# Attention stage of a gated cross-attention and mixture-of-experts block: TensorE turns k and q in pairs, with output products in groups behind them

### What does this kernel compute?

```python
q = (hidden_states @ Wq + bq).reshape(b, s, NH, HD).transpose(0, 2, 1, 3)
k = (encoder_hidden_states @ Wk + bk).reshape(b, se, NKV, HD).transpose(0, 2, 1, 3)
v = (encoder_hidden_states @ Wv + bv).reshape(b, se, NKV, HD).transpose(0, 2, 1, 3)
...
q = _rmsnorm(q, qn_w)
k = _rmsnorm(k, kn_w)
scores = jnp.einsum('bhsd,bhed->bhse', q, k) * scale
...
out = jnp.einsum('bhse,bhed->bhsd', probs, v)
out = out.transpose(0, 2, 1, 3).reshape(b, s, NH * HD)
return out @ Wo
...
x = x + jnp.tanh(g_xattn[0]) * _L0_xattn_ref(_layernorm(x, axis=-1), ctx_2048, ...)
```

### Which lines change?

Turns 0 and 1 are issued one after the other, then output groups 0 and 1 of the tile before; then turns 2 and 3, output group 2, turn 4, the first half of the scores and output group 3. The waits inside `turn_qk`, `output_heads` and `scores` and all other engines' programs are as they were.

```diff
-                for g in range(NKV):
+                for half in range(2):
                     if has(t, 0):
-                        turn_qk(t, g)
-                    if g == 3 and has(t, 0):
+                        turn_qk(t, 2 * half)
+                        turn_qk(t, 2 * half + 1)
+                    if has(t, -1):
+                        output_heads(t - 1, 2 * half)
+                    if half == 1 and has(t, 0):
                         turn_qk(t, 4)
                         scores(t, 0)
                     if has(t, -1):
-                        output_heads(t - 1, g)
+                        output_heads(t - 1, 2 * half + 1)
```

### Where does the old version spend its time?

The page is one execution under the profiler, slowest core; times in us unless marked ns, Lnnn a source line. Parts: engine busy times, 40 slices in busy tenths (PEclk is TensorE's granted clock), DMA queues, the critical chain, the costliest instruction groups (busy, mean ns, idle before and its releaser), DMA issues. The chain is left out here.

```text
span 1264.7 us, 28486 instructions
## 1 busy us (share of the span) xinstructions
PE 1174.9 (93%) x8650; PEld 1045.7 (83%) x8651; DVE 875.3 (69%) x1749; ACT 685.9 (54%) x2423; POOL 685.4 (54%) x881
## 2 busy tenths in 40 slices
PE   4899999999999999999999999859999999999993
PEld 3698898888889888888888988748878889898883
DVE  5778878888887887888788788536544444444474
ACT  5656765765676576577567657322333355555220
POOL 4566776776676677667667766420676000000775
PEclk9799999999999999999999999769999999999996
DMA  7122223213212311321322231163576433333375
GB/s 260 40 72 80 56 62 103 55 55 92 73 55 71 94 55 55 104 61 55 82 83 55 57 100 48 51 195 125 188 229 215 138 117 115 115 107 109 98 248 188
DMA packets 109279, 131.54 MB, mean 104 GB/s; under 512 B 11177, under 2 KB 92466, under 8 KB 108850
## 3 DMA queue, kind: packets, MB, share of 16 engines
q1 hardware_dynamic: 94194, 103.62, 27.8%
q0 software_dynamic: 6144, 16.79, 4.0%
q10 hardware_dynamic: 8896, 10.55, 2.7%
HBM read 63.29 MB, written 50.86 MB: 90 GB/s over the span
## 5 line engine op out<-in xcount | busy, mean ns | idle before, releaser
L405 ACT ACTIVATE sq_junk<-qk 128x128 bf16<-128x128 f32 x640 | 188.5, 298 | 89.6 <-DVE qk L544 89.4
L1161 POOL DMA_INDIRECT ex_all<-sorted_y,slot x64 | 67.7, 1058 | 209.3 <-DMA sorted_y<-raw_p 190.1
L349 POOL TENSOR_TENSOR rnorm<-meansq,neg_half 128x4 f32<-128x4 f32 x160 | 161.7, 1011 | 12.5
L62 PE MATMUL yb<-wo_h,ot_h 128*128 128x256 f32 x512 | 155.3, 303 | 0.0
L331 POOL TENSOR_TENSOR probs<-probs,row_max 128x512 f32<-128x512 f32 x64 | 69.0, 1077 | 151.4 <-DVE row_max L571 151.4
L531 DVE TENSOR_TENSOR qt_l<-turn,qt_h 128x512 f16<-128x512 f32 x128 | 85.6, 689 | 90.5 <-ACT qt_h L492 90.3
L64 PE MATMUL yb<-wo_h,ot_l 128*128 128x256 f32 x512 | 145.1, 283 | 0.0
L63 PE MATMUL yb<-wo_l,ot_h 128*128 128x256 f32 x512 | 144.5, 282 | 0.0
L354 POOL TENSOR_TENSOR qk<-qk,rnorm 128x512 f32<-128x512 f32 x128 | 133.5, 1043 | 10.1
L405 ACT ACTIVATION_READ_ACCUMULATOR sq_junk<-qk 128x1 f32 x640 | 121.4, 190 | 0.0
L544 DVE TENSOR_TENSOR qk<-work,bias 128x512 f32<-128x512 f32 x160 | 106.1, 680 | 19.3 <-PE work L64 18.3
(11 more groups left out here) (218 smaller groups left out, 3830.2 us busy)
## 6 DMA issues: line engine op xcount, KB each, us to landing
v_other<-v_own SPq DMA_DIRECT2D x64, 256.0 KB, 3.7
sorted_x<-zeros SPq DMA_DIRECT2D x32, 288.0 KB, 3.0
raw_p<-sorted_x SPq DMA_DIRECT2D x36, 256.0 KB, 2.7
sorted_y<-raw_p SPq DMA_DIRECT2D x36, 256.0 KB, 2.2
xt<-in_x_dram SPq DMA_DIRECT2D x32, 128.0 KB, 2.1
ct<-in_ctx_dram SPq DMA_DIRECT2D x32, 128.0 KB, 2.2
xr<-in_x_dram SPq DMA_DIRECT2D x32, 128.0 KB, 2.8
x_scratch<-x SPq DMA_DIRECT2D x32, 128.0 KB, 3.1
```

Source lines behind the costliest of these rows:

```text
L62: eng.matmul(out, stat_hi, mov_hi, start=first, stop=False)
L349: pool.tensor_tensor(rnorm[:, s], meansq[:, s], neg_half[:, s], ALU.pow).then_inc(rn_ready, 1)
L405: ins_ = act.activation(sq_junk[:, col:col + HD], qk[:, col:col + HD], ACT.Square, scale=1.0 / QK_GAIN, accum_out=sumsq[:, 4 * j + h:4 * j ...
```

### How fast was the old version?

| | before |
|---|---|
| time, median of 3 runs | 1266.86 us (1266.26 to 1268.35) |
| span of the profiled execution | 1264.7 us |
| TensorE busy over the span | 1174.9 us (93%) |
| VectorE, ScalarE, GpSimd busy | 875.3, 685.9, 685.4 us |
| stretch 40 to 760 us (attention): TensorE busy | 701.48 of 720.00 us, granted clock 1.00 |
| same stretch: VectorE, ScalarE, GpSimd busy | 591.07, 460.98, 495.54 us |

### What was expected?

The prediction took the TensorE-VectorE loop per token tile as the bound: stall less saved switch, 0.38 us, counted as 0.3 to 0.4 us for about 30 tiles, adds 9 to 12 us; 1277 us expected, 1269 to 1282 us.

### Did it help?

New time over old: 1.011, so slower.

| | before | after |
|---|---|---|
| time, median of 4 runs | 1266.56 us (1263.74 to 1268.35) | 1280.20 us (1275.90 to 1280.70) |
| ratio after to before, 95% interval | | 1.011 (1.0093 to 1.0128) |
| span of the profiled execution | 1264.7 us | 1278.2 us |
| TensorE busy | 1174.9 us | 1177.7 us |
| one step of the attention stage, mean of 25 steps | 24.46 us | 24.94 us |

What follows compares the result with a forecast made beforehand.

Steps and rivals of the forecast that it cites:

- The wait of turn 1: TensorE, attention stage: turn 1 waits for VectorE's low-part subtraction to free its PSUM bank, standing still roughly 0.5 us per tile.
- The prediction's way to the other side: Subtraction half a microsecond earlier once tiles settle, no stall; 30 saved switches of 0.08 us give 1264.4 us; faster: chance 0.07.
- The loop: TensorE scores to VectorE's normalised rows and back, each token tile: a TensorE delay lengthens every tile; the 0.49 us wait absorbs nothing.
- The gain from fewer switches: First pair on TensorE: one switch from a turn to output products goes away, saving an estimated 0.08 us.
- The size of the delay: Turn 2 on TensorE starts at 405.22 instead of 404.84 us, 0.38 us later per tile.
- The second pair: Turn 3 goes ahead of output group 2 on TensorE: equal work up to the scores, no added delay counted.

### Why was the prediction right, and where its sum was off?

The main cause: with turns 0 and 1 (the transposes of k and of the first bank of q) issued back to back, turn 1 reaches TensorE before VectorE has read the next tile's input out of the bank that the turn overwrites, and TensorE stands still for half a microsecond in each of about 30 tiles. With the first two turns paired alone the kernel took 1279.34 us; with the same order of TensorE and that subtraction, with the ScalarE copy ahead of it, made one group earlier it took 1265.10 us, the time of the kernel before (1264.60 us beside it, ratio 1.0002 with an interval from 0.9990 to 1.0014). The same earlier subtraction in the old order took 1265.33 us, so it brings nothing unless a turn waits for it.

**The wait of turn 1: right.** The prediction read from one step that the subtraction ends at 401.91 us while TensorE would be ready for turn 1 at about 401.45 us. After the change turn 1 starts 0.97 us behind turn 0, released by that subtraction. An output group of about 1.5 us had stood in the gap and hidden it. The prediction's way to the other side, that the subtraction settles half a microsecond earlier, did not come: it starts 0.15 us behind turn 0 (408.07 to 408.22 us), against 0.17 us before.

**The loop: right.** The prediction held that TensorE's wait of 0.49 us for the rows of the second norm would absorb nothing, because VectorE, which ends it, starts from the scores that TensorE delivers late. After the change this wait is 0.45 us, VectorE takes the scores 0.44 us later behind turn 0, and a step takes 24.94 us instead of 24.46 us. An idle time of the engine is slack only if what ends it does not move with the delay.

**The gain from fewer switches: wrong.** The prediction took the longer distance behind the first output product after a turn, 0.08 us, for the cost of a switch that the pair would save once. With the bank free, the two groups behind the pair are shorter by that much, 2.93 us (401.61 to 404.54 us) against 1.52 and 1.49 us before. But the two turns give it back: they take 0.85 us up to the first output product (400.76 to 401.61 us) where single turns took 0.41 and 0.36 us. Turn 0 to turn 2 takes 3.78 us either way, and the time is unchanged. So the term is 0.00 us, and the faster side of the prediction, 1264.4 us by saved switches (1266.86 less 2.4 us, by its own sum 1264.5), also lacked its base. Why the turns take longer side by side is not shown.

**The size of the delay: a little small.** The prediction put turn 2 at 0.38 us later; it came 0.50 us later. Turn 1 started 0.97 us instead of 0.90 us behind turn 0, because TensorE began 0.14 us behind the end of the subtraction's record where 0.05 us was assumed. From turn 1 to turn 2 it took 3.31 us instead of 3.26 us: turn 1 took 0.40 us up to the first output product (409.04 to 409.44 us) where 0.36 us was put, and the two groups took 2.91 us where 2.90 us was put. A step grew by 0.48 us; 30 times that is 14.4 us, beside 13.6 us measured and 9 to 12 us in the forecast.

**The second pair: right for this kernel by luck.** The prediction called it equal work up to the scores and put no wait there. From turn 2 to the scores the step does take 2.74 us before and after. But with turns 2 and 3 paired alone the kernel took 1273.08 us, 8.5 us more than the kernel before beside it: turn 3's weight load then stands idle 0.30 us in every step and starts 0.11 us after ScalarE has finished scaling that bank of q. In the changed kernel the stall at turn 1 has delayed TensorE by half a microsecond before it gets there, ScalarE itself is done 0.18 us sooner behind turn 0 (4.15 instead of 4.33 us), and no wait is left. The two costs therefore don't add.

**Reading the rows.** The matmul record of turn 1 shows 0.31 us of idle time and its weight load 0.55 us, while the distance from turn 0 to turn 2 grew by 0.50 us. The record of turn 0 lasts 0.66 us in both kernels, though without a wait the output products start 0.41 us behind its start (401.06 to 401.47 us); the first 0.25 us of the standstill lie under that record and count as busy. The Trainium skill (Perfetto Trace Analysis, Per-engine timelines) says that the end of a TensorE instruction in a profile is estimated from the size of the instruction and an SBUF delay, and is not observed. The trace agrees: turn 0's record is equally long whether something follows at once or not. So the busy time of a step rises although it does the same work: over 100 to 700 us TensorE is busy for 588.31 us before and 581.66 us after, by an estimate from the step lengths 23.98 and 24.18 us per step. The distances of starts are what carries a sum.

### What carries over to other kernels?

Before work that stands between two dependent steps of an engine is moved away, list for each step when its last condition comes true on the other engines: the work in between may be what hides that wait, even where the trace shows no wait at all. An engine that is busy 97% of a stretch can still lose the whole of a half-microsecond stall per step when its output starts the chain that ends its next wait. And two such reorderings should be judged together as well as alone, since the first stall can pay for the second.

### What did the runs show of the hardware?

- Eight 128x128 transposes in a row took 0.85 us up to the start of the output products behind them. Four took 0.41 us (turn 0) and 0.36 us (turn 1), each with its own output products behind it, whose first started its successor about 0.08 us late (after 0.20 to 0.21 us instead of 0.12 us). Grouping transposes apart from matmuls saved no time at all: 3.78 us from turn 0 to turn 2 in both orders.
- A matmul that waited for VectorE started 0.14 us behind the end of the record of the subtraction out of PSUM, but 0.05 us behind that of the second norm's rows (416.62 to 416.67 us in the kernel before); a weight load that waited for ScalarE started 0.11 us behind its last record. One hand-over time read from one pair of engines was not good for another pair of instructions of the same engines.
